# Split scores for three slots of the first pair, a later low part of one weight, and one k turn left out

## The diff under test

The scores of slots 5, 6 and 7 become split ones. For each of them ScalarE makes the high parts of its 128x128 piece of k and of its 128x512 piece of q, and GpSimd the low parts. On GpSimd the low part of the out-projection's weight 9 is now made behind the low parts for slot 6. The features of the last chunk's k, which nothing uses for an update, are no longer turned by VectorE (two transposes) nor moved (16 transfers).

```diff
+        SPLIT_EARLY = [5, 6, 7]
...
             def move_k_blocks(pair):
                 sp.wait_ge(p_o, 8 * (pair - 1))
-                for c in range(2):
+
+                for c in range(2 if pair + 1 < PAIRS else 1):
...
             def scores(n):
                 pair, g, c = pgc(n)
-                if pair == 0:
+                if n in SPLIT_EARLY:
+                    pe.wait_ge(a_fh, 2 * SPLIT_EARLY.index(n) + 2)
+                    pe.wait_ge(g_fl, 2 * SPLIT_EARLY.index(n) + 2)
+                elif pair == 0:
                     plain_scores(n)
                     return
-                pe.wait_ge(a_qh, n - 7)
-                pe.wait_ge(g_ql, n - 7)
-                if g == 0 and c == 0:
+                else:
+                    pe.wait_ge(a_qh, n - 7)
+                    pe.wait_ge(g_ql, n - 7)
+                if pair and g == 0 and c == 0:
...
             def q_high(n):
...
-                if n >= 10:
+                if n >= 8:
                     act.wait_ge(p_sc, n - 1)
...
+            def first_pair_high(n):
+                _, g, c = pgc(n)
+                act.wait_ge(v_qf, unit(0, g + 1) + 1)
+                if n == 7:
+
+                    act.wait_ge(p_sc, 6)
+                copy(k_cols(kt_hi[0], g, c), k_cols(kft_first, g, c)).then_inc(a_fh, 1)
+                copy(q_hi[n % 2][:, :, :], qf[g % 2][:, :, chunk_of(c)]).then_inc(a_fh, 1)
...
                 if j == 4:
                     exps(unit(pair, 4))
+                if n == 4:
+                    first_pair_high(5)
+                if n == 5:
+                    first_pair_high(6)
+                    first_pair_high(7)
                 if j == 5 and more:
                     exps(nxt)
...
                 if j == 7:
                     if more:
                         rotated(nxt + 2)
-                        if pair:
+                        if 0 < pair < PAIRS - 2:
                             turn_k_blocks(pair + 1, 1)
...
+            def first_pair_low(n):
+                _, g, c = pgc(n)
+                done = 2 * SPLIT_EARLY.index(n)
+                pool.wait_ge(a_fh, done + 1)
+                nc.gpsimd.tensor_tensor(k_cols(kt_lo[0], g, c), k_cols(kft_first, g, c),
+                                        k_cols(kt_hi[0], g, c).bitcast(F32), ALU.subtract).then_inc(g_fl, 1)
+                pool.wait_ge(a_fh, done + 2)
+                nc.gpsimd.tensor_tensor(q_lo[n % 2][:, :, :], qf[g % 2][:, :, chunk_of(c)],
+                                        q_hi[n % 2][:, :, :].bitcast(F32), ALU.subtract).then_inc(g_fl, 1)
...
+                if n == 4:
+                    first_pair_low(5)
+                if n == 5:
+                    first_pair_low(7)
...
                 if n == 4:
+                    first_pair_low(6)
                     split_weight(9)
```

More of the change, by code:

```diff
@@ L227, in build @@
         a_kh = sem("kt_high_split")
+        a_fh = sem("first_pair_high_split")
         a_kn = sem("k_natural_copied")
@@ L284, in build @@
         g_kl = sem("kt_low_split")
+        g_fl = sem("first_pair_low_split")
         g_set = sem("odd_v_ones_set")
```

## The computation

```python
q, k = rope(x @ Wq.T), rope(x @ Wk.T)      # 16 query heads, 4 kv heads, head size 128
v = x @ Wv.T
qf, kf = elu(q) + 1, elu(k) + 1
def step(carry, inp):                       # over the 1024 positions
    state, z = carry
    q_s, k_s, v_s = inp
    state = state + k_s[..., :, None] * v_s[..., None, :]
    z = z + k_s
    num = einsum('bhe,bhed->bhd', q_s, state)
    den = einsum('bhe,bhe->bh', q_s, z)[..., None] + EPS
    return ((state, z), num / den)
x = layernorm(x + scan(step) @ Wo.T)
# ternary weights w1, w3, w2
x = layernorm(x + (silu(x @ w1.T) * (x @ w3.T)) @ w2.T)
```

## The kernel as it stood

| what | value |
|---|---|
| median of three runs | 264.38 us |
| profiled execution, time | 264.89 us |
| profiled execution, span | 263.1 us |
| TensorE matmul busy | 256.5 us, 97% |
| VectorE busy | 213.9 us, 81% |
| ScalarE busy | 147.0 us, 56% |
| GpSimd busy | 130.2 us, 49% |
| granted TensorE clock, mean | 0.996 |
| all waits that the profile gives for TensorE matmuls | 1.1 us on the first memset, 0.5 us on the low part of the attention, 0.2 us (at 187.5 us) on a product by cos |

### One profiled run, no edit

How to read it: one execution, slowest core, us unless ns; L and a number is a source line. 1 busy time by engine, 2 the same in 40 slices (tenths; PEclk the granted TensorE clock), 3 DMA queues, 4 the chain that set the end, 5 groups by cost and what they waited for, 6 DMA issues and landing times.

```text
span 263.1 us, 5275 instructions
## 1 busy us (share of the span) xinstructions
PE 256.5 (97%) x1980; PEld 241.6 (92%) x1980; DVE 213.9 (81%) x399; ACT 147.0 (56%) x217; POOL 130.2 (49%) x87
## 2 busy tenths in 40 slices
PE   8999999999999999999999999999999999999992
PEld 7878888999999999999999999997999999999991
DVE  2976969999975979979859699999998869558674
ACT  4795777546645756292644454726174455532864
POOL 0995775448653264357724445295354325312550
PEclk9999999999999999999999999999999999999998
DMA  7944000505700010011100000111100000100102
GB/s 262 409 149 159 0 2 5 158 1 211 247 0 2 0 42 1 2 25 18 27 14 2 0 2 1 21 23 17 25 0 0 2 0 4 40 2 0 39 5 80
DMA packets 15013, 13.16 MB, mean 50 GB/s; under 512 B 9762, under 2 KB 11788, under 8 KB 14988
## 3 DMA queue, kind: packets, MB, share of 16 engines
q1 hardware_dynamic: 14556, 12.17, 14.6%
q10 hardware_dynamic: 432, 0.66, 0.7%
HBM read 10.73 MB, written 1.05 MB: 45 GB/s over the span
## 4 chain that ended last, share of the span: by engine, by line
PE 87%; DVE 6%; SPq 4%; issue 1%; DMA 1%; ACT 0%; DVEq 0%
PE ps L476 18%; PE ps L628 14%; PE ps L577 10%; PE ps L579 8%; PE ps L670 7%; PE ps L558 5%; PE ps L601 5%; SPq L388 4%; PE ps L696 3%; PE ps L452 3%; PE ps L541 3%; PE ps L509 2%; PE ps L586 2%; PE ps L488 2%; PE ps L610 1%; PE ps L792 1%
## 5 line engine op out<-in xcount | busy, mean ns | idle before, releaser
L1634 POOL TENSOR_TENSOR by_sin<-by_sin,cos_sin 128x1024 f32<-128x1024 f32 x18 | 44.4, 2466 | 43.9 <-ACT by_sin L832 43.9
L832 ACT ACTIVATE by_sin<-ps 64x1024 f32<-64x1024 f32 (+1 forms) x40 | 39.1, 978 | 30.0 <-PE ps L476 29.1
L1639 POOL TENSOR_TENSOR q_lo<-qf,q_hi 128x512 fp32r<-128x512 f32 x24 | 34.6, 1441 | 30.0 <-ACT q_hi L832 30.0
L579 PE MATMUL ps<-state,qf 128*128 128x129 f32 x224 | 43.3, 275 | 0.0
L476 PE MATMUL ps<-xc_lo,w_hi 128*128 128x256 f32 x144 | 43.0, 298 | 0.2 <-DVE by_cos L1129 0.2
L476 PE MATMUL ps<-xc_hi,w_hi 128*128 128x256 f32 x144 | 40.6, 282 | 0.0
L476 PE MATMUL ps<-xc_hi,w_lo 128*128 128x256 f32 x144 | 40.6, 282 | 0.0
L579 PEld LDWEIGHTS ps<-state,qf 128*128 128x128 f32 x224 | 34.0, 192 | 0.0
L1129 DVE TENSOR_TENSOR by_cos<-ps,cos_sin 128x1024 f32<-128x1024 f32 x18 | 22.0, 1220 | 14.5 <-ACT by_sin L832 14.5
L628 PE MATMUL ps<-wo_hi,at_lo 128*128 128x256 f32 x116 | 33.0, 284 | 0.5 <-DVE at_lo L1233 0.5
L628 PE MATMUL ps<-wo_lo,at_hi 128*128 128x256 f32 x116 | 32.7, 282 | 0.0
(11 more groups left out here) (168 smaller groups left out, 668.0 us busy)
## 6 DMA issues: line engine op xcount, KB each, us to landing
raw_ffn<-wo_t SPq DMA_DIRECT2D x4, 512.0 KB, 3.2
raw_ffn<-w_t SPq DMA_DIRECT2D x3, 640.0 KB, 4.4
raw_ffn<-w_in SPq DMA_DIRECT2D x3, 512.0 KB, 7.7
xt<-x_t SPq DMA_DIRECT2D x4, 256.0 KB, 6.5
raw<-w_in SPq DMA_DIRECT2D x2, 512.0 KB, 6.1
x_all<-x_seq SPq DMA_DIRECT2D x2, 512.0 KB, 6.3
out<-x_all SPq DMA_DIRECT2D x7, 128.0 KB, 1.7
cos_sin<-tables SPq DMA_DIRECT2D x3, 256.0 KB, 4.5
```

The lines of the kernel that those rows point to most:

```text
L579: last = nc.tensor.matmul(o, qf[(GROUPS * pair + g) % 2][:, h, c * P:(c + 1) * P], state[:, g, 0:VW], start=False, stop=True)
L832: return nc.scalar.activation(out_ap, in_ap, ACT.Copy)
L1634: nc.gpsimd.tensor_tensor(by_sin[u % 2][:, :, :], by_sin[u % 2][:, :, :], sin, ALU.mult).then_inc(g_sin, 1)
L1639: nc.gpsimd.tensor_tensor(q_lo[n % 2][:, :, :], qf[(GROUPS * pair + g) % 2][:, :, c * P:(c + 1) * P], q_hi[n % 2][:, :, :].bitcast(F32), A ...
```

## Timing with the edit

New time over old: 1.0083, so slower.

The changed kernel took 266.45 us (median, 265.94 to 267.10), the kernel before 264.56 us beside it: the ratio is 1.0083, with a 95% interval of 1.0060 to 1.0106. It is 2.2 us slower by the ratio (1.6 to 2.8 us). The profiled execution has a span of 265.3 us, against 263.1 us.

What follows compares the result with a forecast made beforehand. The prediction took TensorE to bound the kernel in both places changed; 0.7 us from the turn plus 0.24 us from the scores, about 0.9 us in all, gave 263.5 us, with a range of 262.9 to 264.6 us.

Steps and rivals of the forecast that it cites:

- The gain of the scores: Slots 5 to 7: a split score takes 0.70 us instead of 0.86 us, 0.48 us in all, half taken as lost.
- The slack behind it: Low part of the attention ends at 58.85 us; TensorE wants it at about 59.27 us, 0.3 us sooner after the change.
- GpSimd's extra work: Three pieces each of q and k delay weight 9's low part and stretch VectorE's two additions, losing half the scores' gain.
- The strongest way to the other side: Slots 5 and 6: GpSimd slows VectorE, then is late for slot 8; 264.8 us; slower by over 0.5%: 0.05.
- the delayed low part of the attention: VectorE, slowed by GpSimd through slots 5 and 6, delivers this part over 1.5 us late.
- The late low part of q for slot 8: GpSimd is late with it too, which costs TensorE about 1.6 us against 1.2 us won.
- The gain of the turn: Slot 23: without the last chunk's k turn VectorE has over 1.6 us more, so TensorE saves 0.7 us.
- the two waits of TensorE around 182 and 187 us: Slot 23's 0.52 us for the attention's low part, and 0.2 us at 187.5 us on a product by cos; both should go.

Runs made afterwards that it cites:

- the turn alone: The kernel before with only the last chunk's k not turned and not moved: 264.40 us against 264.22 us, ratio 0.9994.

## Looking back

### Why the prediction was wrong

**The gain of the scores was over-sized.** The prediction took 0.16 us for each of three scores, 0.48 us in all, and took half of it as kept. The kernel with split scores but without GpSimd's low parts for slots 6 and 7 gained 0.20 us between slots 4 and 8. Two scores gave it 0.29 us by the end of slot 6's projection (its last matmul starts at 58.70 us instead of 58.99 us); the out-projection behind it then waits for the low part of the attention, which VectorE has ready no earlier (58.87 us), and starts at 58.93 us instead of 59.11 us. The size of a score was nearly right. The slack behind it was smaller than the prediction read: it took 59.27 us from the chain for the moment when TensorE wants the low part of the attention, and the timeline of the kernel before has that matmul at 59.11 us, 0.26 us behind the end of that low part (58.85 us):

```profile
59.11 0.28 PE L628 MATMUL ps<-wo_hi,at_lo 128*128 128x256 f32 x1
```

**GpSimd's extra work was seen, and its price was sized wrongly; this is the main cause.** The prediction said that VectorE's additions would stretch beside GpSimd and took half of the scores' gain, 0.24 us, for it. In the changed kernel's trace it costs about ten times as much (2.37 us net, with 0.2 us of the shorter scores in it). VectorE operations with both inputs in SBUF and GpSimd's subtractions exclude each other for whole instructions. Before the change the low part of weight 9 ended 0.95 us behind the issue of VectorE's first addition, and only that one waited; the pair took 3.16 us. The low parts for slot 6 push weight 9 by 1.7 us, to where it shuts out the second addition for its 2.4 us, and the pair takes 4.67 us. TensorE then waits 1.54 us for the low part of the attention and 0.79 us for the next product by cos, and by slot 8 is 2.37 us late, net of the shorter scores. The scores part alone took 266.61 us; the same kernel without GpSimd's low parts for slots 6 and 7, and so with weight 9 at its old time, took 264.59 us. With only slot 5 split, and the turn left out, the kernel took 264.20 us, against 264.22 us for the kernel before. Whether the low parts or weight 9's new place weighs more was not tried apart.

This is what the Trainium skill states in "SBUF — State Buffer", section "Who interferes with whom": "A DVE instruction with two SBUF inputs contends with a GpSimd instruction that reads SBUF". The section "Terms" of the same page of the Trainium skill calls the shared pair of ports exclusive and "held for the full instruction", and says that the loser blocks and does not share. The traces agree: weight 9 shows 3.37 us instead of 2.41 us while an addition runs, the second addition about 3.3 us for 1.1 us of work, and the operation that reads PSUM stays at 0.68 us. Cutting weight 9 into four instructions brought the pair of additions to 3.02 us, but GpSimd then waited for VectorE several times (5.77 us for the four) and TensorE waited 1.96 us for a low part of q. That kernel took 267.37 us; its traced execution also lost 1.51 us in a stretch at a granted clock of 0.50, and the two of its four executions with the usual mean clock took 266.80 and 266.92 us, within the changed kernel's range.

**The strongest way to the other side came closest, and its chance was too small.** It named the delayed low part of the attention, over 1.5 us late, and gave the slower side 264.8 us in all, with 0.05 for slower by over 0.5%. The delay came: TensorE waited 1.54 us. The measured 266.45 us is still over 1.6 us slower than this way's sum. The late low part of q for slot 8 that it named did not cost anything in the changed kernel; the product by cos in slot 7 did, 0.79 us. The sum also set off 0.7 us for the turn, which the times do not show.

**The gain of the turn was read from one execution.** The prediction took 0.7 us for the two waits of TensorE around 182 and 187 us. Against that same trace, leaving the turn out gives 1.2 us. But a second trace of the unchanged kernel has neither wait and is 1.2 us ahead there, and what differs ahead of it is one transfer issue of 1.91 us in the one trace and of 0.98 us, one place later, in the other. With the turn left out alone the kernel took 264.40 us against 264.22 us (0.9973 to 1.0015), so nothing measurable is left. Of 21 runs of the kernel before, 5 were above 265.1 us; of 20 runs beside them with the turn left out (alone, or with only slot 5 split), none was above 264.72 us. That fits a wait that comes in some executions only. How often it comes is open: of 29 later runs of the kernel before, only one was above 265.1 us.

**The start varies too, and the fastest executions show the change without either.** The first score started at 19.29 us in the changed kernel's trace and at 18.28 us in that of before; over all eight traces it lies between these two. In the traces of the changed kernel, of the scores part alone and of the turn alone, the time lost ahead of it is one in which TensorE's matmuls follow each other at half pace for longer: up to about 6.8, 5.8 and 7.2 us, against 4.96 us in the kernel before. In the kernels with four pieces and with slot 5 alone a wait of 0.46 and 0.30 us for GpSimd's low part of a weight stands ahead of it. Why the full pace came later was not settled. With only the turn left out it started at 19.27 us and that execution had a span of 262.9 us, but other executions of the same kernel had 261.8 us, the shortest of the kernel before as well, so a late start is not bound to the change. The fastest executions compare best, as they most likely have neither a late start nor a wait behind the turn (they have no trace): 263.60 us before and 263.63 us without the turn; 265.94 us for the changed kernel and 265.94 us with the scores part alone. The difference, 2.34 us, fits the 2.37 us lost between slots 4 and 8. How often the start is late or the turn is waited for was not settled: three of the four traces of kernels with the turn show its waits.

### What to carry to other kernels

When work is added to GpSimd, lay its instructions out in time against those VectorE operations that read two operands from SBUF, and charge the later of two that meet with the rest of the other one, not with a share of it; four small low parts, and the shift of 1.7 us that two of them gave one instruction of 2.4 us, cost over ten times what the shorter scores brought. Shorter instructions let VectorE in sooner but let GpSimd be shut out more often, so look at what waits for either. Before a slower time is put down to an edit, look at the granted clock of that execution. A wait that is read from one trace and hangs on a transfer's issue should be seen in a second trace before its removal is counted.

### What the runs showed of the hardware

- A shut-out engine shows its wait as busy time: a subtraction of 128x128 on GpSimd shows 0.46 us or 1.44 us, an operation of 128x1024 on VectorE 1.22 us or 2.36 us.
- The two engines took the shared access in turn: in each case read here, the one that had waited went next. With four short GpSimd instructions this cost GpSimd 2.4 us more than one long one did.
- In each of the eight traces one of the 16 issues of the first moved chunk of the last pair took from 0.98 to 1.91 us where the median is 0.60 us: the 14th in five traces (1.56 to 1.91 us), the 15th in three (0.98 to 1.35 us). In the four traces with the turn VectorE waited for the blocks where it was 1.65 to 1.91 us (0.71 to 1.06 us of wait) and did not where it was 0.98 us.
- In one execution TensorE waited 1.96 us, ran for 0.8 us, and then had a granted clock of 0.50 (1.2 GHz) from 73.2 to 76.5 us: matmuls of 128x256 started every 0.21 us instead of every 0.12 us, and 1.51 us were lost.
